# Selection products in float32r halves, gate rows read in single-row requests, and new step orders, in a deformable convolution with a mixture of experts

### What does this kernel compute?

```python
# x [4, 64, 16, 16]; every pixel and tap (9) gets an offset (y, x) and a mask from a first convolution
om = conv3x3(_ln_c(x), w_off) + b_off                 # 27 channels
ys, xs = pixel + tap + offset                          # fractional positions
sampled = bilinear(_ln_c(x), ys, xs) * sigmoid(mask)   # [B, C, 9, 16, 16]
x = x + einsum('bckhw,ock->bohw', sampled, w_dcn)
t = tokens(x)                                          # 1024 tokens of 64
xf = _ln_t(t)
gate_logits = xf @ Wg + bg                             # 8 experts
top_w, top_i = top_k(gate_logits, 2); top_w = softmax(top_w)
for e in range(8):
    h = gelu(xf @ W1[e] + b1[e])                       # [1024, 256]
    out = out + w_dense[:, e:e + 1] * (h @ W2[e] + b2[e])
x = from_tokens(t + out)
```

### Which lines change?

The selection matrix is held in float32r, and each operand of the selections is split into a part rounded to float32r and a rest (row_hl, last_hl). The splitting is done by two new steps on ScalarE (xhi, yhi) and four on VectorE (xlo, ylo, lhi, llo). Each selection is then two products that add up in PSUM. The buffer of the second half's gates now shares its memory with row_hl. Each read of gate rows is one request per half of the partitions, with one source row broadcast to 64, in place of one request with an outer dimension of two. VectorE builds the tables of the base grid (kbase) behind the first pair's statistics (stats0), and the integer tables (kint) behind its normalisation. VectorE normalises three of a pair's four tiles and ScalarE one, before two and two. The lists of all engines and the homes of the steps in PSUM are new; of them the lists of TensorE, VectorE and the DMA queue are shown.

```diff
 PE_ORDER = (
-    "baseM0 xnT0 early4 conv0 xnT1 RM0 conv1 RA0 PJ0.1 RA1 RM1 SL0 PJ3.0 PJ0.0 PJ1.0 PJ1.1 SX1 SY1.0 SY1.1 SX0 PJ2.0 SY0.1 M0.3 "
-    "SY0.0 M0.4 M0.2 M0.0 M0.1 PJ3.1 PJ2.1 oT0 M1.0 M1.1 xT0 M1.4 gate0 H0.1.1 H0.2.0 H0.0.1 H0.1.0 M1.2 M1.3 wdT0 H0.0.0 H0.2.1 "
-    "oT1 O0.1 O0.0 O0.2 xT1 H0.3.1 gate1 H0.3.0 H1.0.1 H1.1.0 H1.1.1 O0.3 wdT1 H1.2.0 H1.0.0 H1.3.0 H1.2.1 H1.3.1 O1.0 O1.1 O1.2 "
-    "F0 O1.3.1 O1.3.0 Fa1.1 Fa1.0 F1.1 F1.0 "
+    "baseM0 xnT0 early4 conv0 xnT1 PJ0.1 RA0 RM0 conv1 PJ1.0 RA1 RM1 SL0 PJ1.1 PJ2.0 SX1 SY1.1 PJ0.0 PJ3.0 SY1.0 PJ3.1 SX0 SY0.0 "
+    "M0.3 SY0.1 M0.4 M0.2 M0.0 M0.1 PJ2.1 oT0 M1.0 M1.2 xT0 M1.4 gate0 H0.0.1 H0.0.0 H0.1.1 H0.2.0 M1.3 wdT0 H0.1.0 H0.2.1 M1.1 "
+    "H0.3.1 oT1 O0.0 O0.2 O0.1 xT1 H0.3.0 gate1 H1.0.1 H1.1.0 O0.3 wdT1 H1.2.0 H1.1.1 H1.3.1 H1.0.0 H1.2.1 H1.3.0 O1.0 O1.1 O1.2 "
+    "O1.3.0 F0 O1.3.1 Fa1.0 Fa1.1 F1.0 F1.1 "
 ).split()
...
 DVE_ORDER = (
-    "kz0 kzero0 kint0 kbase0 stats0 stats1 nb0 xn0.0 kpick0 xpu0 xn1.0 nb1 om0 xpu1 ksel0 om1 hl0 hlm0 hx0 hx1 hx3 hm0 hl1 hlm1 "
-    "hm3 hx2 psl0 hm2 ps1.0.1 ps1.0.0 ps1.1.1 ps1.1.0 pd3.1 ps0.1.1 ps0.1.0 pd3.4 ps0.0.0 ps0.0.1 pd2.0 pd2.1 pd3.0 xr0 st0 pd2.4 "
-    "lna0 pd2.2 pd2.3 top0 idx0 pd3.2 pd3.3 wd0 xr1 st1 lna1 tmp0.1 tmp0.0 tmp0.2 top1 idx1 wd1 tmp0.3 tmp1.0 tmp1.1 tmp1.2 "
-    "tmp1.3.1 fin0 tmp1.3.0 fin1.1 fin1.0 "
+    "kz0 kzero0 stats0 kbase0 stats1 nb0 xn0.0 kint0 nb1 xpu0 xn1.0 kpick0 om0 ksel0 xpu1 hx1 hx0 hm0 om1 hl0 hlm0 lhi0 xlo0 llo0 "
+    "hx3 ylo0 hx2 hl1 hm2 hlm1 psl0 hm3 ps1.1.0 ps1.1.1 ps1.0.1 ps1.0.0 ps0.0.1 ps0.0.0 ps0.1.0 pd3.0 pd3.4 ps0.1.1 pd2.0 pd3.2 "
+    "xr0 st0 pd2.2 pd2.4 lna0 pd3.3 top0 pd2.3 idx0 wd0 pd3.1 pd2.1 xr1 st1 lna1 tmp0.2 tmp0.0 tmp0.1 top1 idx1 wd1 tmp0.3 tmp1.0 "
+    "tmp1.1 tmp1.2 tmp1.3.0 tmp1.3.1 fin0 fin1.0 fin1.1 "
 ).split()
...
 SP_ORDER = (
-    "wr3 wr2 rd3.1 rd2.0 rd3.4 rd2.1 rd3.0 rd2.4 rd2.2 rd2.3 rd3.2 rd3.3 gw0 gr0.0 gr0.1 gw1 gr1.0 gr1.1 "
+    "wr2 wr3 rd2.0 rd3.0 rd3.4 rd3.2 rd2.2 rd2.4 rd3.3 rd2.3 rd3.1 rd2.1 gw0 gr0.1 gr0.0 gw1 gr1.0 gr1.1 "
 ).split()
...
-        rowsel = sb("rowsel", [P, 2 * 3 * P])
+        rowsel = sb("rowsel", [P, 2 * 3 * P], F32R)
...
+        row_hl = sb("row_hl", [P, 2, 2, 2, HW], F32R)
+        last_hl = sb("last_hl", [C, 2, HW], F32R)
...
-        spread1 = sb("spread1", [P, PAIRS, HT])
+        spread1 = row_hl[:, :, :, :, :].bitcast(F32).rearrange("p a c i t -> p a c (i t)").rearrange("p a c n -> p (a c) n")
...
         def read_gates(engine, h, i):
-            flat = gates[h, :, :].rearrange("(e j) t -> e j t", e=2)[:, 2 * i:2 * i + 2, :].rearrange("e j t -> e (j t)")
-            engine.dma_start(spread[h][:, 2 * i:2 * i + 2, :], flat.unsqueeze(1).broadcast_to([2, O, 2 * HT])).then_inc(gates_spread[h, i], 16)
+            for half in range(2):
+                first = PAIRS * half + 2 * i
+                flat = gates[h, first:first + 2, :].rearrange("j t -> (j t)")
+                engine.dma_start(spread[h][half * O:(half + 1) * O, 2 * i:2 * i + 2, :].rearrange("p j t -> p (j t)"),
+                                 flat.unsqueeze(0).broadcast_to([O, 2 * HT])).then_inc(gates_spread[h, i], 16)
...
-                    for t in range(2 * NT * b + NT, 2 * NT * (b + 1)):
+                    for t in range(2 * NT * (b + 1) - 1, 2 * NT * (b + 1)):
...
+                elif kind == "xhi":
+                    act.wait_ge(rows_neg, upto("hx0", "hx1"))
+                    act.activation(row_hl[:, 0, 1, :, :], hrow[:, 0:2, 1, :], ACT.Copy).then_inc(rows_high, 1)
+                elif kind == "yhi":
+                    act.wait_ge(rows_made, upto("hm0"))
+                    act.activation(row_hl[:, 0, 0, :, :], hrow[:, 0:2, 0, :], ACT.Copy).then_inc(rows_high, 1)
...
-                    for t in range(2 * NT * b, 2 * NT * b + NT):
+                    for t in range(2 * NT * b, 2 * NT * (b + 1) - 1):
...
+                elif kind in ("xlo", "ylo"):
+                    c = int(kind == "xlo")
+                    act_steps = [s for s in ACT_ORDER if kind_of(s) in ("xhi", "yhi")]
+                    dve.wait_ge(rows_high, act_steps.index(f"{kind[0]}hi0") + 1)
+                    dve.tensor_tensor(row_hl[:, 1, c, :, :], hrow[:, 0:2, c, :], row_hl[:, 0, c, :, :].bitcast(F32), ALU.subtract).then_inc(rows_split, 1)
+                elif kind == "lhi":
+                    dve.wait_ge(last_made, upto("hlm0"))
+                    dve.tensor_copy(last_hl[:, 0, :], hlast[:, 0, :]).then_inc(last_high, 1)
+                elif kind == "llo":
+                    dve.wait_ge(last_high, 1)
+                    dve.tensor_tensor(last_hl[:, 1, :], hlast[:, 0, :], last_hl[:, 0, :].bitcast(F32), ALU.subtract).then_inc(last_split, 1)
...
-                    dve.wait_ge(gates_spread[h, j // 2], 16)
+                    dve.wait_ge(gates_spread[h, j // 2], 32)
...
+            def select_rows(step, c, which):
+                split_steps = [s for s in DVE_ORDER if kind_of(s) in ("xlo", "ylo")]
+                pe.wait_ge(rows_split, split_steps.index("xlo0" if c == 1 else "ylo0") + 1)
+                for n_hl in range(2):
+                    for g in range(GROUPS):
+                        part = slice(32 * g, 32 * g + 32)
+                        last = pe.matmul(four_banks(step)[g // 2][:, g % 2 * 512:(g % 2 + 1) * 512], which(part), row_hl[part, n_hl, c, :, :],
+                                         start=(n_hl == 0), stop=(n_hl == 1))
+                return last
...
                 elif kind == "SX":
                     take_four(step, (x_saved, upto(f"ex{b}.0")), (x_saved, upto(f"ex{b}.1")))
                     pe.wait_ge(rowsel_ready, 1)
-                    pe.wait_ge(rows_neg, upto("hx0", "hx1"))
-                    for g in range(GROUPS):
-                        part = slice(32 * g, 32 * g + 32)
-                        last = pe.matmul(four_banks(step)[g // 2][:, g % 2 * 512:(g % 2 + 1) * 512], sel_x[part, b, :], hrow[part, 0:2, 1, :],
-                                         start=True, stop=True)
-                    last.then_inc(x_spread, 1)
+                    select_rows(step, 1, lambda part: sel_x[part, b, :]).then_inc(x_spread, 1)
                 elif kind == "SY":
                     take_four(step, (at_ready, upto(f"ps{b}.{n[1]}.0")), (at_ready, upto(f"ps{b}.{n[1]}.1")))
                     pe.wait_ge(rowsel_ready, 1)
-                    pe.wait_ge(rows_made, upto("hm0"))
-                    for g in range(GROUPS):
-                        part = slice(32 * g, 32 * g + 32)
-                        last = pe.matmul(four_banks(step)[g // 2][:, g % 2 * 512:(g % 2 + 1) * 512], sel_y[part, b, n[1], :], hrow[part, 0:2, 0, :],
-                                         start=True, stop=True)
-                    last.then_inc(y_spread, 1)
+                    select_rows(step, 0, lambda part: sel_y[part, b, n[1], :]).then_inc(y_spread, 1)
                 elif kind == "SL":
                     take_four(step, (xl_saved, 1), (at_last, 1))
                     pe.wait_ge(rowsel_ready, 1)
-                    pe.wait_ge(last_made, upto("hlm0"))
+                    pe.wait_ge(last_split, 1)
                     for z in range(1 + ST):
-                        for i in range(2):
-                            part = slice(32 * i, 32 * i + 32)
-                            if z == 0:
-                                there, which = four_banks(step)[0][:, i * 512:i * 512 + HW], sel_x[part, 1, :]
-                            else:
-                                first = i * 512 + (z - 1) * HW
-                                there, which = four_banks(step)[1][:, first:first + HW], sel_y[part, 0, z - 1, :]
-                            last = pe.matmul(there, which, hlast[part, 0, :], start=True, stop=True)
+                        for n_hl in range(2):
+                            for i in range(2):
+                                part = slice(32 * i, 32 * i + 32)
+                                if z == 0:
+                                    there, which = four_banks(step)[0][:, i * 512:i * 512 + HW], sel_x[part, 1, :]
+                                else:
+                                    first = i * 512 + (z - 1) * HW
+                                    there, which = four_banks(step)[1][:, first:first + HW], sel_y[part, 0, z - 1, :]
+                                last = pe.matmul(there, which, last_hl[part, n_hl, :], start=(n_hl == 0), stop=(n_hl == 1))
                     last.then_inc(l_spread, 1)
```

More of the change, by code:

```diff
@@ L70 @@
     (
-        "xnT0 O1.3.1 "
+        "xnT0 wdT0 O0.0 "
     ),
     (
[L74 to L77, removed]
+        "conv0 M0 M1 O0.2 wdT1 F0 "
     ),
@@ L82 @@
     (
-        "M0 oT0 xT0 O0.2 O1.3.0 "
+        "conv1 xT1 Fa1.0 "
     ),
     (
-        "M1 xT1 wdT1 F0 "
+        "baseM0 O1.1 O1.3.1 "
     ),
     (
-        "conv0 O1.0 O1.2 Fa1.0 "
+        "xT0 O0.1 O1.0 O1.2 "
     ),
     (
-        "O0.0 O0.3 O1.1 Fa1.1 "
+        " "
+    ),
+    (
```

(12 more changed lines are left out.)

### Where does the old version spend its time?

One profiled execution on the slowest core, in us unless ns is written; L12 is line 12 of the kernel. 1 busy time (PEld: TensorE's weight loads), 2 busy tenths in 40 slices (PEclk: granted clock), 3 DMA queues, 4 the chain that ended last, 5 costly groups with the idle time before them and its releaser, 6 DMA issues.

```text
span 119.6 us, 1623 instructions
## 1 busy us (share of the span) xinstructions
PE 85.9 (72%) x544; PEld 43.7 (37%) x544; DVE 52.8 (44%) x160; ACT 42.6 (36%) x77; POOL 11.8 (10%) x18
## 2 busy tenths in 40 slices
PE   5979999867999697999993029109999910498050
PEld 5955665222465364455331015004333300134050
DVE  6985558298995669961340040029020000400331
ACT  4076799918000301692801004004868360000000
POOL 3330000000000040000110003004040000220030
PEclk9999999999999999999999855955799995557755
DMA  3484001599999999700011111100000111111011
GB/s 113 111 268 173 0 8 47 147 264 272 278 269 275 270 280 273 201 3 0 16 52 55 49 47 58 55 30 0 0 4 21 52 53 48 49 52 52 25 47 44
DMA packets 7695, 12.14 MB, mean 101 GB/s; under 512 B 1464, under 2 KB 3576, under 8 KB 7688
## 3 DMA queue, kind: packets, MB, share of 16 engines
q1 hardware_dynamic: 7544, 11.95, 34.9%
q10 hardware_dynamic: 144, 0.10, 0.3%
HBM read 11.16 MB, written 0.88 MB: 101 GB/s over the span
## 4 chain that ended last, share of the span: by engine, by line
DMA 39%; PE 22%; issue 12%; DVE 9%; SPq 6%; ACT 4%; POOL 3%; POOLq 1%; DVEq 0%; ACTq 0%
DMA at<-gate_rows 18%; DMA spread<-gate_rows 10%; PE banks L930 7%; DMA spread_hats<-hat_rows 6%; PE banks L890 4%; SPq L320 4%; PE banks L807 2%; DMA hat_rows<-hlast 2%; DMA gate_rows<-wt 2%; POOL rs L380 2%; SPq L317 2%; ACT hrow L496 2%; PE banks L941 2%; DVE x_hats L740 1%; DVE xn L725 1%
## 5 line engine op out<-in xcount | busy, mean ns | idle before, releaser
L930 PE MATMUL banks<-x2s,w_sb 64*128 64x512 f32 x64 | 18.8, 726 | 12.8 <-DVE x_hats L740 12.8
L536 ACT ACTIVATE at<-banks,b_col 128x512 f32<-128x512 f32 x32 | 19.6, 691 | 14.4 <-PE banks L930 12.3
L941 PE MATMUL banks<-at,w_sb 128*64 128x512 f32 (+1 forms) x72 | 17.1, 621 | 7.1 <-DVE x_hats L740 7.1
L930 PEld LDWEIGHTS banks<-x2s,w_sb 64*128 64x128 f32 x64 | 6.9, 227 | 20.6 <-DVE x_hats L740 14.3
L740 DVE SCALAR_TENSOR_TENSOR x_hats<-banks,b_col,spread 128x512 f32<-128x512 f32 (+1 forms) x5 | 3.0, 638 | 22.8 <-DMA spread<-gate_rows 22.8
L334 DVE TENSOR_TENSOR spread_hats<-spread_hats 128x1024 f32<-128x1024 f32 (+1 forms) x10 | 11.0, 1114 | 2.6 <-DMA spread_hats<-hat_rows 2.6
L740 DVE SCALAR_TENSOR_TENSOR x_hats<-banks,b_col,at 128x512 f32<-128x512 f32 x4 | 2.9, 749 | 20.7 <-DMA at<-gate_rows 17.0
L941 PEld LDWEIGHTS banks<-at,w_sb 128*64 128x64 f32 x72 | 5.5, 155 | 17.2 <-DVE x_hats L740 8.0
L704 DVE TENSOR_TENSOR at<-banks,x_hats 128x1024 f32<-128x1024 f32 x8 | 9.4, 1218 | 2.6 <-PE banks L855 2.6
L380 POOL TENSOR_TENSOR rs<-ve,power 128x4 f32<-128x4 f32 x4 | 4.4, 1106 | 54.2 <-DVE ve L571 50.8
L890 PE MATMUL banks<-spread_hats,proj 128*64 128x256 f32 x72 | 8.4, 383 | 0.0
(11 more groups left out here) (100 smaller groups left out, 85.5 us busy)
## 6 DMA issues: line engine op xcount, KB each, us to landing
spread_hats<-hat_rows SPq DMA_DIRECT2D x24, 256.0 KB, 6.4
w_sb<-in_w SPq DMA_DIRECT2D x2, 512.0 KB, 4.4
at<-gate_rows SPq DMA_DIRECT2D x2, 512.0 KB
spread<-gate_rows SPq DMA_DIRECT2D x2, 512.0 KB
spread_hats<-hat_rows SPq DMA_DIRECT2D x6, 128.0 KB, 5.2
hat_rows<-hrow SPq DMA_DIRECT2D x4, 128.0 KB
wdcn<-in_w_dcn SPq DMA_DIRECT2D x1, 288.0 KB, 3.2
xt<-in_x_tok SPq DMA_DIRECT2D x2, 128.0 KB, 2.4
```

What stands on the lines that cost most here:

```text
L536: act.activation(hid[:, m % H_RING, half, c, :], two_banks(f"H{h}.{j}.{c}")[:, half * 512:(half + 1) * 512], ACT.Gelu, bias=b1_col[:, col: ...
L930: last = pe.matmul(two_banks(step)[:, half * 512:(half + 1) * 512], w1_sb[rows_, j, c * P:(c + 1) * P], x2s[rows_, 2 * h:2 * h + 2, :], st ...
L941: last = pe.matmul(part(bank(step)[O * half:O * half + O, :]), w2_sb[:, j + PAIRS * half, c, :], part(hid[:, (PAIRS * h + j) % H_RING, hal ...
```

### What were the times without the change?

| | before |
|---|---|
| time, median of 3 | 123.73 us (122.6 to 124.85) |
| time of the profiled execution | 121.41 us |
| span in its profile | 119.6 us |
| TensorE busy | 85.9 us (72%) |
| VectorE busy | 52.8 us (44%) |
| ScalarE busy | 42.6 us (36%) |
| DMA, granted clock of TensorE | 12.14 MB in 7695 packets; 0.869 of full speed |

### What happened to the run time?

New time over old: 0.7262, so faster.

| | before | after |
|---|---|---|
| time, median of 10 | 122.42 us | 87.61 us (87.22 to 89.76) |
| ratio, 95% interval | | 0.7262, 0.7202 to 0.7322 |
| time of the profiled execution | 121.41 us | 89.52 us |
| span in its profile | 119.6 us | 87.7 us |
| TensorE busy | 85.9 us (72%) | 77.2 us (88%) |

The median of before is now over ten runs; the prediction started from three, 123.73 us. Executions of one kernel differ by some per cent, and the profiled one after is among the slow, 1.9 us above its median, so the two profiles differ by 31.9 us where the medians differ by 34.8.

The account below looks back on a forecast made before the run. Gate-row reads on two of 16 DMA engines were taken to set the time from the first gates on: 123.7 - 21.4 (idle) - 7 (clock) - 2 (front, selections) - 2 (tail) + 1 (new waits) = 92.3; predicted 92 us, between 87 and 98.

Parts of the forecast that it names:

- the gate rows, read by two DMA engines: From the first gates on, gate-row reads set the time: waits of 21.69 us in the first half, 12.19 in the second.
- 64 outer rows would use all engines: Gate-row reads: without the outer dimension of two, requests use all 16 DMA engines; still landing on two would give about 125 us.
- 257 GB/s and some 6 us for the megabyte of a half: Gate-row reads of a half: about 4 us at 257 GB/s, some 6 with latency, instead of over 20, hidden behind layers.
- 21.4 us of idle time in two stretches: TensorE's idle stretches during gate-row reads, 11.9 and 9.6 us: nearly all of the 21.4 us should go.
- 2 us behind the last gates: The tail behind the last gates gets shorter, saving about 2 us.
- 7 us for the clock: TensorE kept busy gets the full clock, in the idle stretches and those behind: about 7 us more saved.
- the terms for idle time, clock and tail: Savings of 21.4 us from TensorE's idle time, 7 from the full clock and 2 from the tail behind the last gates.
- the front and the selections: Start of the kernel and float32r selections together save about 2 us; six splitting steps eat most of the selections' saving.
- new waits: Waits that the change brings in would take back 1 us of the savings.

### Why was the prediction right?

**The main cause.** The forecast held that one thing makes the time: the gate rows, read by two DMA engines. It was right, and the mechanism with it. With the new reads alone, and everything else as before, the kernel took 88.77 us; the whole change takes 87.61, and the kernel before took 122.06 and 122.42 in two series of runs. With the old reads put back into the changed kernel it took 119.83 us.

**That 64 outer rows would use all engines.** It was argued from other requests, whose outer dimension is 16 and which kept all engines busy, and holds: the DMA share is 0.13 with an outer dimension of two, 0.26 with four, 0.51 with eight, and 0.80 to 0.87 with 64. Four requests in place of two, each with an outer dimension of two, stay at 0.14 and 49 GB/s, so the number of requests isn't the cause. The Trainium skill says so in DMA: Bandwidth & Descriptors, section "Why a DMA increments its semaphore by 16 and not by 1": the number of engines is the largest one up to 16 that divides the slowest dimension (of size above 1) of both sides. By that rule two, four, eight and 16 engines are used here. The traces agree for the first three to 0.01; the shares of 0.80 to 0.87 rule out eight engines, but as averages they don't count the engines up to 16.

**How long the reads take.** Forecast were 257 GB/s and some 6 us for the megabyte of a half. Measured were 188 and 190 GB/s in the changed kernel, and with the new reads alone 7.0 us from the first request (58.18 us) to the product with the second pair's gates (65.17 us); before, that was 22.4 us (57.75 to 80.12). The rate was forecast too high. In the changed kernel this cost nothing: VectorE never waited for gates there. With the new reads alone VectorE waited 7.12 us for those of the second half, and 24 products of TensorE took 5.71 us in place of 5.39, so the reads still cost some 0.3 us there.

**Idle time and clock.** Forecast were 21.4 us of idle time in two stretches and 2 us behind the last gates, together 23.4, and 7 us for the clock. With the same 152 instructions behind the second half's first transpose, TensorE's idle time fell by 24.3 us and its busy time by 7.5 us as the granted clock rose from 0.75 to 1.00: 31.8 us in all, where 30.4 were forecast.

**What was off.** The sum gave 92.3 us and the kernel took 87.61, at the low end of 87 to 98. By the medians, 1.3 us of the 4.7 us lie in the start (122.42 us over ten runs, for 123.73 over three) and 2.9 us in the reads: they alone took the kernel from 122.06 to 88.77 us, which is 33.3 us, where the terms for idle time, clock and tail add up to 30.4. For the front and the selections 2 us were forecast, less 1 us for new waits. All parts but the reads bring 1.2 us by the medians (88.77 to 87.61), with intervals that overlap, so this size is not shown. The new waits didn't come: 2.7 us of idle time stay behind the transpose.

The profiles of before and after mislead on the front, since the granted clock differs: after, it was 0.51 from 8.0 to 9.7 us and 0.63 from there to 12.1, and the 32 warming and convolution products there took 1.6 us longer than before. A selection of hats on TensorE fell from 1.14 to 0.74 us, yet VectorE's products of the spread hats began at 24.88 us for 23.58. That is the clock and not the splitting: with only the reads changed, and the clock as low in front, they began at 25.18 us. So the new front with its six splitting steps gains 0.3 us up to there. With the selections back in fp32 and the full clock they began at 23.92 us. That kernel took 89.13 us, also with an interval that overlaps, so whether the split selections gain a us in the end stays open. Building the tables behind the statistics moved the statistics from 3.57 to 3.27 us only, since there they wait for their input.

### What carries over to other kernels?

A DMA share that stays at 2/16 while a large request runs suggests that the request uses two engines: look at its outermost dimension, and turn a broadcast of a few source rows into requests in which the many destination rows are outermost. Price a wait of TensorE twice, by the idle time and by the clock behind it; here that was 24.3 and 7.5 us. Half a repair may keep most of the second price: with the gate rows read over eight outer blocks in place of two (and written four times) the kernel still took 103.31 us, where 64 outer rows give 88.77. TensorE was busy for 31.72 us behind the transpose there, for 27.19 with 64 outer rows and 34.71 before, so 4.5 of the 7.5 us stayed. Before you put a later start down to a new step, compare the granted clock ahead of it in both profiles: here a start that was 1.3 us later was the clock's doing.

### What did the runs show of the hardware?

For this broadcast the rate per busy engine falls as more are in use. With rows of 4 KB broadcast from DRAM, two engines moved 51 GB/s (25 each), four 97 (24 each), eight 134 (17 each), and at a share of 0.80, or 12.8 engines, 188 (15 each). I had reckoned with 25 GB/s each up to eight. The engines as such can do more: while all 16 fetched weights and input, from 8.0 to 9.7 us of the changed kernel, they moved 381 GB/s, 24 each. No run here shows what holds them back in the broadcast.

The clock falls after short gaps too. With the gate rows read over eight outer blocks TensorE stopped for 3.67 us, and the 20 hidden products that followed took 2.08 us at a granted clock of 0.50 and 5.51 us at 0.66; the same 20 took 1.13 and 3.93 us in the kernel that read with 64 outer rows and had no such gap.

The clock can fall in front as well, in some executions and not in others. In three of the eight profiles (the changed kernel, the new reads alone, eight outer blocks) it was 0.62 to 0.65 from 8.0 to 12.5 us. TensorE had stood idle for 1.48, 1.71 and 1.73 us just ahead, since the warming products before that gap had run faster (the last 8 took 1.34 to 1.49 us, in the other profiles some 1.9) and were done sooner. In the other five this gap was 0.74 to 1.18 us and the recorded clock 1.00. (In one of these, with the old reads put back, the 8 warming products behind the gap still took 1.91 us, as long as ahead of it, so the record doesn't tell all of the clock in this stretch.) The price shows with the front of before: VectorE's products of the spread hats began at 25.18 us in both profiles in which the clock had fallen, and at 23.57 to 23.58 us in the three in which it had not.
